# First dense stage of a graph network: the layer norm's reciprocal roots of a round are made by one power on GpSimd instead of by VectorE's guess and Newton steps

### What is the reference?

```python
h = jnp.maximum(_layernorm(x, axis=-1), 0.0)     # (x - mean) / sqrt(var + 1e-5)
h = jax.nn.relu(h @ W_in + b_in)
# in the first layer, for all nodes, and for the source and the target rows of the edges:
x_r = h @ Wskip[0] + bskip[0]
# beta is a sigmoid of products of x_r and of the aggregated messages
```

### Which lines change?

GpSimd computes `ve = var + eps` with one instruction and `rstd = ve ** -0.5` with another. For round 0 it does so at turn 7, ahead of its gathers of round 1. For every later round it does so at lag 6, after the gathers of the following round in its program. VectorE only makes nb, at lag 6 as before, after a wait for rstd. What leaves VectorE is `ve`, two steps of the guess and three Newton steps of three instructions each; nb, the thirteenth instruction of the chain, stays there.

```diff
--- before.py
+++ after.py
@@ -242,8 +242,7 @@
         xn = ph.sb("xn", [TILE, 2, TILES, D])
         st = ph.sb("st", [TILE, 2, U * TILES, 3])
         rstd, nb = (ph.sb(n, [TILE, 2, U * TILES]) for n in ("rstd", "nb"))
-        ve, half_bits, guess_bits = ph.sb("ve", [TILE, U * TILES]), ph.sb("half_bits", [TILE, U * TILES], I32), ph.sb("guess_bits", [TILE, U * TILES], I32)
-        root, part = ph.sb("root", [TILE, 2, U * TILES]), ph.sb("part", [TILE, 2, U * TILES])
+        ve, power = ph.sb("ve", [TILE, U * TILES]), ph.sb("power", [TILE, U * TILES])
         h0, sig = ph.sb("h0", [128, 2, CH]), ph.sb("sig", [128, 2, CH])
         h1, y = ph.sb("h1", [128, DST, CH]), ph.sb("y", [128, SRC, CH])
         cont, ywn = ph.sb("cont", [128, 2, CH]), ph.sb("ywn", [128, CH])
@@ -265,7 +264,7 @@
         h1_stored, y_stored = ph.stored("h1_stored", DST), ph.stored("y_stored", SRC)
         names = "stats rstd nb xn xn2 xT h0 w_in h1 xz sig y ystats ywn"
         m = Group(**{n: ph.stage(n + "_made") for n in names.split()})
-        root_step = ph.count("root_step")
+        root_step, power_made, ve_made = ph.count("root_step"), ph.count("power_made"), ph.count("ve_made")
         x_full = lambda k: 16 if k % U < DST else 16 * TILES
 
         def chunk(k):
@@ -401,7 +400,27 @@
 
-                steps(chunks, [(0, fetch), (0, number_nodes)])
+                def root(k):
+                    r = k // U
+                    pool.wait_ge(m.stats, made(k))
+                    pool.tensor_scalar(ve[:], st[:, r % 2, :, 2], 1.0 / D, EPS, ALU.mult, ALU.add).then_inc(ve_made, 1)
+                    pool.wait_ge(m.xn, made(k - 2 * U))
+                    pool.wait_ge(m.xn2, made(k - 2 * U))
+                    pool.wait_ge(ve_made, r + 1)
+                    if r == 0:
+                        pool.wait_ge(power_made, 1)
+                    pool.tensor_tensor(rstd[:, r % 2], ve[:], power[:], ALU.pow).then_inc(m.rstd, 1)
+
+                def first_root(k):
+                    if k == U - 1:
+                        root(k)
+
+                def next_root(k):
+                    if k % U == U - 1 and k >= U:
+                        root(k)
+
+                pool.memset(power[:], -0.5).then_inc(power_made, 1)
+                steps(chunks, [(0, fetch), (0, number_nodes), (2, first_root), (6, next_root)])
 
             @block.vector
             def _(dve):
@@ -461,33 +480,13 @@
                     elif k == 3 * U + 2:
                         dve.tensor_scalar(endi[:], lifted[:], float(NOWHERE), None, ALU.add).then_inc(ends_made, 1)
 
-                def guess_root(k):
-
+                def make_nb(k):
                     if k % U != U - 1:
                         return
-                    dve.wait_ge(m.stats, made(k))
-                    after(dve.tensor_scalar(ve[:], st[:, k // U % 2, :, 2], 1.0 / D, EPS, ALU.mult, ALU.add))
-                    after(dve.tensor_scalar(half_bits[:], ve[:].bitcast(I32), 1, None, ALU.logical_shift_right))
-                    after(dve.tensor_scalar(guess_bits[:], half_bits[:], -1.0, float(0x5f3759df), ALU.mult, ALU.add))
-
-                def newton(i):
-
-                    def step(k):
-                        if k % U != U - 1:
-                            return
-                        s = k // U % 2
-                        guess = root[:, i - 1] if i else guess_bits[:].bitcast(F32)
-                        after(dve.tensor_tensor(part[:, 0], ve[:], guess, ALU.mult))
-                        after(dve.scalar_tensor_tensor(out=part[:, 1], in0=part[:, 0], scalar=-0.5, in1=guess, op0=ALU.mult, op1=ALU.mult))
-                        if i == 2:
-                            dve.wait_ge(m.xn, made(k - 2 * U))
-                            dve.wait_ge(m.xn2, made(k - 2 * U))
-                        after(dve.scalar_tensor_tensor(out=rstd[:, s] if i == 2 else root[:, i], in0=part[:, 1], scalar=1.5, in1=guess,
-                                                       op0=ALU.add, op1=ALU.mult))
-                        if i == 2:
-                            dve.scalar_tensor_tensor(out=nb[:, s], in0=st[:, s, :, 1], scalar=-1.0, in1=rstd[:, s],
-                                                     op0=ALU.mult, op1=ALU.mult).then_inc(m.nb, 1)
-                    return step
+                    s = k // U % 2
+                    dve.wait_ge(m.rstd, made(k // U))
+                    dve.scalar_tensor_tensor(out=nb[:, s], in0=st[:, s, :, 1], scalar=-1.0, in1=rstd[:, s],
+                                             op0=ALU.mult, op1=ALU.mult).then_inc(m.nb, 1)
 
                 def make_xn(k):
                     q, s = k % U, k // U % 2
@@ -524,7 +523,7 @@
                     dve.wait_ge(m.ywn, made(r))
                     dve.bn_stats(w.wends[:, r * 6:r * 6 + 6], ywn[:]).then_inc(m.ystats, 1)
 
-                steps(chunks, [(12, make_xn), (2, stats), (2, make_gates), (2, make_ends), (19, make_y), (20, ystats), (3, guess_root), (4, newton(0)), (5, newton(1)), (6, newton(2))])
+                steps(chunks, [(12, make_xn), (2, stats), (2, make_gates), (2, make_ends), (19, make_y), (20, ystats), (6, make_nb)])
 
             @block.tensor
             def _(pe):
```

### What does the profiler show before the change?

How to read it: one execution, slowest core, us unless ns; L and a number is a source line. 1 busy time by engine, 2 the same in 40 slices (tenths; PEclk the granted TensorE clock), 3 DMA queues, 4 the chain that set the end, 5 groups by cost and what they waited for, 6 DMA issues and landing times. The chain is left out here.

```text
span 2186.2 us, 31042 instructions
## 1 busy us (share of the span) xinstructions
PE 1943.1 (89%) x7584; PEld 1105.4 (51%) x7584; DVE 1611.9 (74%) x3468; ACT 1311.2 (60%) x2509; POOL 1218.4 (56%) x944
## 2 busy tenths in 40 slices
PE   3899999989999698889588789699999999699997
PEld 2444444444333344444333334477777777355554
DVE  6799999967699899999434489777777775455553
ACT  3688888862212577777333311588888885566662
POOL 7466665508870333333488423655555555788874
PEclk9899999999899899999789889799999999799999
DMA  6888888845221799999644225799999994644431
GB/s 176 257 259 259 260 258 254 253 146 113 54 56 40 240 369 369 360 365 367 218 122 122 76 90 192 276 360 346 341 348 341 343 315 131 179 127 124 125 99 25
DMA packets 283372, 478.33 MB, mean 219 GB/s; under 512 B 78551, under 2 KB 155236, under 8 KB 283070
## 3 DMA queue, kind: packets, MB, share of 16 engines
q1 hardware_dynamic: 232971, 443.20, 60.5%
q0 software_dynamic: 46400, 33.03, 7.2%
q10 hardware_dynamic: 3824, 0.13, 0.1%
HBM read 274.28 MB, written 202.55 MB: 218 GB/s over the span
## 5 line engine op out<-in xcount | busy, mean ns | idle before, releaser
L401 POOL DMA_INDIRECT first_x<-in_x,first_index x200 | 262.9, 1314 | 156.9 <-ACT first_xn L595 85.2
L796 POOL DMA_INDIRECT second_entry<-node_map,second_si x100 | 129.2, 1292 | 198.5 <-DVE src_row L811 168.8
L1030 POOL TENSOR_TENSOR last_xh<-hd 125x512 f32<-125x512 f32 x100 | 127.9, 1280 | 179.2 <-DVE last_x L1058 179.0
L1123 PE MATMUL last_psO<-W2b,last_hid 128*125 128x128 f32 x1600 | 190.9, 273 | 0.0
L1114 PE MATMUL last_psH<-last_g,W2a 128*128 128x500 f32 x400 | 185.6, 586 | 1.3 <-DVE last_hid L1076 1.3
L1123 PEld LDWEIGHTS last_psO<-W2b,last_hid 128*125 128x125 f32 x1600 | 182.4, 188 | 0.9 <-issue 0.9
L213 ACT ACTIVATE last_xn<-last_x,last_nb,last_rstd 125x128 f32<-125x128 f32 x400 | 164.0, 487 | 0.7 <-DVE last_nb L1070 0.7
L1165 POOL DMA_INDIRECT out<-elast_o,elast_ends x100 | 128.0, 1280 | 49.0 <-issue 44.0
L555 PE MATMUL first_psW<-first_h,W_in 128*128 128x500 f32 x300 | 153.5, 594 | 0.0
L1165 POOL DMA_INDIRECT node_map<-att_er,att_idx x100 | 130.0, 1300 | 33.9 <-issue 29.9
L1157 POOL DMA_INDIRECT att_rows<-h_rows,src_row x100 | 130.9, 1309 | 30.5 <-issue 29.9
(11 more groups left out here) (288 smaller groups left out, 5077.6 us busy)
## 6 DMA issues: line engine op xcount, KB each, us to landing
hd<-h_rows SPq DMA_DIRECT2D x50, 512.0 KB, 5.8
first_x<-in_x SPq DMA_DIRECT2D x99, 256.0 KB, 2.8
hd<-in_x SPq DMA_DIRECT2D x49, 512.0 KB, 7.0
hT<-first_h SPq DMA_DIRECT2D x100, 250.0 KB, 3.1
yT<-first_y SPq DMA_DIRECT2D x100, 250.0 KB, 2.3
yT<-second_y SPq DMA_DIRECT2D x50, 500.0 KB, 7.3
hd<-yT SPq DMA_DIRECT2D x50, 500.0 KB
h_rows<-second_rows SPq DMA_DIRECT2D x50, 448.0 KB, 7.5
```

What stands on the lines that cost most here:

```text
L401: pool.indirect_dma_start(x[:, to % X, j], None, a["x"], bass.IndirectOffsetOnAxis(index[:, end, r % 2, j:j + 1], 0), bounds_check=last_no ...
L796: pool.indirect_dma_start(entry[:, q], None, scratch.node_map, bass.IndirectOffsetOnAxis(si[:, q], 0), bounds_check=last_node, oob_is_err= ...
L1030: pool.tensor_tensor(xh[:, q % 4], xin(q), hin(q), ALU.add).then_inc(m.xh, 1)
L1123: last = pe.matmul(psO[q % 2][0:TILE, j * D:(j + 1) * D], tile_cols(hid[:, q % 4, h], j, False), w.W2b[:, h], start=(h == 0), stop=(h == 1))
```

### How long did it take before?

| what | value |
|---|---|
| time, median of 3 (lowest, highest) | 2191.03 us (2189.14, 2195.44) |
| profiled execution, its own time and its span | 2187.99 us, 2186.2 us |
| busy over the span: TensorE, VectorE, ScalarE, GpSimd | 89%, 74%, 60%, 56% |
| first dense stage | from the start to about 475 us, 25 rounds |
| GpSimd between its gathers in a round of the steady part (309 to 313.5 us) | idle 4.46 us |
| 200 to 251 us, DMA share of the core's engines | 0.85, 258 GB/s |
| 438 to 455 us (loads and statistics over): TensorE, VectorE, ScalarE busy | 17.00, 14.96, 14.86 of 17 us |
| the same stretch: granted TensorE clock | 1.00 |

### What was predicted before the run?

VectorE was taken to set the steady pace, with TensorE the limit after the change. A gain of 20 us less 9 us at the start made it 11 us faster: 2180 us, 8 times in 10 between 2169 and 2191.

### Faster or slower?

The kernel now needs 0.66% more time.

The changed kernel takes 2207.88 us (median of 7, 2200.28 to 2213.39) against 2191.77 us for the kernel before (median of 7, 2189.14 to 2197.37). The ratio is 1.0066, 95% interval 1.0048 to 1.0085: slower by two thirds of a per cent. The profiled execution of the changed kernel took 2200.28 us.

A forecast was written before the change was run, and what follows sets the result against it.

The forecast's parts named there:

- the start: Rounds 0 and 1: round 1's root waits behind sixteen gathers, about 52 instead of 42.8 us; everything behind moves back 9 us.
- VectorE set the pace of the stage: Steady first dense stage: VectorE busy 49.53 of 51 us, TensorE 48.30; without twelve small instructions a round TensorE becomes the limit.
- The term: Steady rounds between 64 and 438 us: TensorE's idle 0.9 us a round is gained in about 22 rounds, 20 us.
- The step that failed: GpSimd's power for 24 columns with the step ahead of it: 1 to 2 us, estimated from 0.575 us for one column.
- the wrong room: GpSimd in steady rounds: the estimated 1 to 2 us was said to fit its idle 4.46 us between gathers.
- the iota would hold VectorE's normalization again: Start of round 1: the iota directly follows the root on GpSimd, and VectorE's normalization beside it takes as long as it.
- The way to the other side: GpSimd delays VectorE a microsecond a round, loads cannot speed up: half of 20 us lost, start costs 14, 2195 us; no separate chance.

### Why was the prediction wrong?

The main cause first. The power on GpSimd takes 4.21 us for 24 columns, 25 times. In the steady part it fills GpSimd's round to 17.37 us (12.55 us of gathers, 4.82 us of root), which is more than the 17.15 us that VectorE had set, so nothing of what VectorE saved reached the end. In the start, two of these powers and the order of gathers and roots on GpSimd put the nb of round 1 (the bias for which both normalizing engines wait) 15.4 us back. With the power replaced by a multiplication of 0.235 us the kernel took 2181.26 us, 0.9963 of the kernel before, where the changed kernel takes 1.0066.

Forecast were 20 us gained in the steady rounds and 9 us lost at the start, 2180 us in all, and a loss of over 0.3% was given a chance of 0.07. In the profiled executions the first round behind a stall for loads near 100 us had its nb 13.56 us later than before (124.33 instead of 110.77 us), and the 19 rounds from there to round 23 took 329.21 instead of 325.94 us. So of the 28 us between forecast and median some 23 lie in the steady rounds and some 5 in the start.

1. That VectorE set the pace of the stage, and that TensorE would be the limit without the twelve instructions, was right. With the roots of rounds 0 and 1 back on VectorE and a multiplication in the place of the power, TensorE was busy 50.83 of 51 us at full clock, the round took 16.31 instead of 17.15 us, and the kernel 2173.91 us, a ratio of 0.9934 to the kernel before. The term was forecast as 0.9 us a round for 22 rounds, 20 us; it measured 0.84 us a round for 19 rounds, 16 us in the trace and 14.5 us by the ratio. The rounds ahead of the stall for loads count less: in that kernel the nb of round 3 came 2.6 us earlier than before, that behind the stall only 1.3 us, since the stall grew from 8.8 to 10.1 us.

2. The step that failed is the size of the root on GpSimd (the reciprocal roots of a round), estimated at 1 to 2 us from a power of one column (0.575 us). It measured 4.21 us for the power and 4.82 us with the step ahead of it and the gaps. The row of one column was scaled as if nearly all of it were fixed cost. Powers of 1, 12 and 24 columns took 0.575, 2.31 and 4.21 us: 0.16 us a column over some 0.4 us fixed.

3. The same step compared this estimate with the wrong room. GpSimd idled 4.46 us a round while a round took 17.15 us. In the round that was forecast, near 16.2 us, its room is that round less its gathers, about 3.7 us. A root of 4.82 us overruns either; one of 3.47 us, with the power on half of the columns, just fitted, and the round was at TensorE's 16.31 us.

4. The start was seen in kind, gathers behind the root of round 0 and the root of round 1 behind gathers, and missed in size for the same reason. The forecast moved the nb of round 1 from 42.8 to 52 us, the profile has it at 58.20. With a multiplication in place of the power it stood at 50.73 us, so the order of gathers and roots costs 7.9 us and the length of the two powers the other 7.5. With the roots of rounds 0 and 1 back on VectorE the kernel took 2190.61 us, a ratio of 1.0004 (0.9988 to 1.0020): the start is about 13.6 us of the loss, nearly all of it. That the iota would hold VectorE's normalization again was right: 6.67 us beside an iota of 6.79. By the Trainium skill, "SBUF — State Buffer", section "Who interferes with whom", GpSimd and a VectorE instruction that runs in a mode with two ports share one pair of them, and whichever instruction comes first keeps it to its end. The trace agrees for the iota, but not for the power (point 5).

5. The way to the other side, put at 2195 us, was not what happened. It had GpSimd's new instructions hold up VectorE directly, by a microsecond a round, and the loads unable to run faster. In the changed kernel 24 of VectorE's normalizing instructions began while a power ran and took 0.34 to 0.35 us each, as the median of all (0.346 us), where beside the iota one took 6.60 us; and with the multiplication in the place of the power the DMA share rose from 0.83 to 0.88. That it put the start at 14 us, near the 13.6 measured, is luck: it gave no working for the 14.

### What carries over to other kernels?

When work moves to an engine that has idle time, add up that engine's whole round (all that it does in one round, the moved work included) and compare it with the round that is hoped for, not with the idle time of the round that is there. Price the moved instruction at its own size: where the trace has it at one small size only, its slope is unknown, and the range must hold a cost per element. And follow the first rounds by themselves, since an engine with a fixed program order that used to run ahead now waits there for results from others.

### What did the runs show of the hardware?

On GpSimd the kind of arithmetic sets the cost. With the same operands of 125 partitions by 24 float32 numbers a multiplication took 0.235 us and a power 4.21 us, eighteen times as long. The VectorE product of that size in Newton's step took 0.167 us in the kernel before, so for a multiplication of this size the two engines stand 1.4 to 1. By the Trainium skill, "GPSIMD Engine Reference", section "Performance versus the Vector engine", an addition of two float32 tensors of 2048 columns takes GpSimd 1.96 times as long as VectorE. No run has a power of this size on VectorE.

Whether an instruction of GpSimd holds up VectorE depends on which instruction it is. Beside the iota of 6.79 us one normalizing instruction of VectorE took 6.60 us. Begun while a power of 4.21 us ran, the same instruction took its usual 0.34 to 0.35 us. Why the two differ no run here shows.
